# A graph attention layer whose gather adds into the pre-activation

## The chip, the cores and the metric

The kernel runs on one NeuronCore of a Trainium2 chip. Its engines run side by side and meet through semaphores: TensorE (PE; PEld is its weight load), VectorE (DVE), ScalarE (ACT), GpSimd (POOL), and SyncE (SP), which issues plain transfers. SBUF is the memory on the core, PSUM the eight banks that TensorE sums into, HBM the memory outside. The metric is the device time of one execution in microseconds.

## The reference

The program is a graph layer, an expert layer, another graph layer and another expert layer, each after a layer norm and with a residual. The change touches only the first graph layer, which is a stack of three attention layers (k = 0, 1, 2) on 1250 nodes of 512 features and 20000 edges with two attributes each:

```
for k in range(3):
    xl = x @ Wl[k] + bl[k];  xr = x @ Wr[k] + br[k]
    ef = ea2 @ We[k]                       # edges, and one loop edge per node
    m = leaky_relu(xl[src2] + xr[dst2] + ef, 0.2)
    alpha = segment_softmax(m @ att[k], dst2)
    out = segment_sum(xl[src2] * alpha[:, None], dst2) + b_out[k]
    x = relu(layernorm(out + x) * gamma[k] + beta[k])
```

The sum in brackets, `xl[src2] + xr[dst2] + ef`, is called the pre-activation below. Since alpha sums to one over the edges of a node, and xr is the same for all edges of a node, the sum of alpha times the pre-activation is the sum of alpha times xl, plus xr of the node, plus the alpha-weighted attributes times We.

## The kernel before

Nodes are cut into NT = 10 blocks of 128. Edges are sorted by destination block and padded, so that each *super* of 256 edges (two *tiles* of 128) belongs to one block; there are NSUP = 88 supers, and four of them make a *batch*. For each layer TensorE projects xl and xr of all nodes (L1030). VectorE adds the biases, puts xl with three further columns into `xlx` (row width XW = 516: 512 features, the share of att that doesn't depend on the sign, a column of ones, spare ones) and SP stores it as the table `xl_d` in HBM. xr is kept in three bf16 parts, `xr3`. The attributes' weights are kept as `wez`.

Then each node's own (loop) edge is done (`own_rows`, `own_logits`; L1380 to L1402), and then `flow(k)` runs over the supers in one order on all engines, as a loop over 12 supers with a head and a tail:

- GpSimd gathers the 128 rows of a tile from the table with an indirect transfer into one of 24 places of `ring` (L665). A place is free again when the weighted sum of the super 12 earlier is done (s_pb). The first 24 gathers run while VectorE still does the own rows.
- TensorE, step c: the pre-activation of super c without xl, in PSUM banks 0 to 2: per tile three bf16 matmuls of the one-hot rows with xr3 (L950) and one of the attributes with `wez` (L951). For each fourth tile it also adds the gathered row by a four-byte identity matmul (L954). Then the weighted sum of super c - 8 (L988, LAG = 8), two halves of 257 columns in banks 5 and 6. In steps 0, 1 and 2 of a batch also the transposed logits (L959), the masked logits (L964 to L970) and the maxima at the edges (L977) of the batch before.
- VectorE, step c: for three of four tiles adds the gathered row to the PSUM bank (L1416) and then for all tiles forms the logit, max(z, 0) times att summed along the row (L1419). In the batch's steps 0, 2, 3 also the finished logits (L1449, L1451, split L1280 to L1286), the running maxima (L1460 to L1472) and the exponents (L1478, L1480). Then it merges the weighted sum of super c - 8 into the sums in `xlx` (L1491).
- ScalarE makes the weights of a tile, exponent times one-hot: Exp of the rescaling factors (L749) after the running maxima, the exponents in three small steps (L755 to L761), and per tile an Abs and a Relu (L770, L776).

After the flow VectorE divides by the sum of weights and adds the residual (L1617 to L1623), takes the layer norm (L1259 on; gamma and beta are loaded at L497 when the last weighted sum is done) and hands the rows to the next layer's transposes (L921).

The order on each engine is the order of the program. Banks 0 to 2 are free again, before, when VectorE has read them.

Of the kernel before, what the change touches and what calls it, by code (L numbers as in the profile page):

```python
# [13 lines left out]
P = 128  # L14
# [19 lines left out]
HS = 257  # L34
STEPS_IN_BODY = 47
# [13 lines left out]
ADDS = NT + TILES * 3 // 4  # L49
# [83 lines left out]
def build(nc, a, out):  # L133
    ctx = ExitStack()
    with ctx:
# [86 lines left out]
        zr = RW[:, 0:1024].rearrange("p (b d) -> p b d", b=2)  # L222
        tmp880 = RW[:, 0:NT * NSUP].rearrange("p (n s) -> p n s", n=NT)
# [161 lines left out]
        s_zd = sem("s_zd")  # L385
        s_st = sem("s_st")
# [65 lines left out]
        def _(sp):  # L452
# [18 lines left out]
            for k in range(3):  # L471
# [148 lines left out]
        def _(pool):  # L620
# [21 lines left out]
            def gathers(k, table):  # L642
# [4 lines left out]

                def supers(i, first, count):
                    for c in range(first, first + count):
# [3 lines left out]
                        if i is not None or c >= SLOTS:  # L653
                            pool.wait_ge(s_pb, lin(i, SLOTS, NSUP * k + c - SLOTS + 1))
                        pool.sem_inc(s_pass, 1)
                        if c % BAT == BAT - 1 and (i is not None or b + 1 < BATCHES):
                            for used in range(c - 11, c - 7):
                                if used >= 0:
                                    pool.wait_ge(s_g[used % SLOTS], lin(i, 32, arrived(k, used)))
                            pool.sem_inc(s_pass, 1)  # L660
                            indices(i, b + 1, (at + 1) % 3)
                        for j in range(2):
                            u = 2 * c + j
                            index = idxr[:, UN * at + u % UN:UN * at + u % UN + 1]
                            pool.indirect_dma_start(ring[u % (2 * SLOTS)], None, table,  # L665
                                                    bass.IndirectOffsetOnAxis(ap=index, axis=0)).then_inc(s_g[c % SLOTS], 16)

                indices(None, 0, 0)
                supers(None, 0, SLOTS)
# [4 lines left out]
            for k in range(3):  # L674
# [8 lines left out]
                pool.wait_ge(s_wez, k + 1)  # L683
# [37 lines left out]
        def _(act):  # L721
# [19 lines left out]
            def flow(k):  # L741

                def step(i, c):
                    b = c // BAT
                    per, at = SLOTS // BAT, BATCHES * k + b
                    if c % BAT == 2 and c >= BAT and b <= BATCHES:
# [17 lines left out]
                    if 0 <= sup < NSUP:  # L764
# [3 lines left out]
                        for j in range(2):  # L768
                            t = 2 * sup + j
                            act.activation(wring[:, t % 4, :], iota, ACT.Abs, scale=-1.0,  # L770
                                           bias=slots[:, span(i, 2 * SLOTS, t, 1), 1:2].rearrange("p t c -> p (t c)")).then_inc(s_ab, 1)
                        for j in range(2):
# [5 lines left out]
                        last.then_inc(s_wb, 1)  # L778
                    if c % BAT == 0 and c >= BAT and b <= BATCHES:
                        act.wait_ge(s_lt, lin(i, per, at))  # L780
                        act.copy(lpT[0:3 * GT, :], bank(7, P)[0:3 * GT, :]).then_inc(s_ltc, 1)

                for c in range(SLOTS):
# [16 lines left out]
            for k in range(3):  # L800
# [17 lines left out]
                flow(k)  # L818
                root(k + 1)
# [85 lines left out]
        def _(pe):  # L905
# [28 lines left out]
            def flow(k):  # L934
# [4 lines left out]
                def preactivation(i, c):  # L939
                    n = pe.value_load(nidx[0:1, span(i, SLOTS, c, 1)], min_val=0, max_val=NT - 1)  # L940
                    for j in range(2):
                        t = 2 * c + j
                        u, b = t % (2 * SLOTS), bank(t % 3)
                        if t >= 3:
                            if t % 4 == 2:
                                pe.wait_ge(s_st, lin(i, 2 * SLOTS, COLS * k + NT + t - 3))
                            else:
                                pe.wait_ge(s_zd, lin(i, 2 * SLOTS * 3 // 4, ADDS * k + NT + (t - 3) // 4 * 3 + (t - 3) % 4 + 1))
                        for part in range(3):
                            mmul(b, onehots(i, t, 1), xr3f[:, bass.ds(n * (3 * D) + part * D, D)], start=(part == 0), stop=False)  # L950
                        last = mmul(b, eaT[:, span(i, SLOTS * 2 // 4 * P, t // 4 * P, P)], wez[:, t % 4, :], start=False, stop=t % 4 < 3)  # L951
# [3 lines left out]
                        last.then_inc(s_z, 1)  # L955
# [36 lines left out]
                def step(i, c):  # L992
                    if c < NSUP:
                        preactivation(i, c)
# [10 lines left out]

                for c in range(SLOTS):
# [14 lines left out]
            for k in range(3):  # L1021
# [59 lines left out]
                for n in range(NT):  # L1081
                    if n >= 3:
                        pe.wait_ge(s_zd, ADDS * k + n - 2)
# [4 lines left out]
                pe.wait_ge(s_zd, ADDS * k + NT)  # L1088
                flow(k)
            transposed(3 * NT, 1, 3, hin_block)  # L1090
# [160 lines left out]
        def _(dve):  # L1251
# [122 lines left out]
            def own_rows(k):  # L1374

                for n in range(NT):
                    dve.wait_ge(s_z, COLS * k + n + 1)
                    if n >= 2:
                        dve.wait_ge(s_st, COLS * k + n - 1)
                    v.tensor_tensor(zr[:, n % 2, :], bank(n % 3), xlx[:, n, 0:D], ALU.add).then_inc(s_zd, 1)  # L1380
                    dve.wait_ge(s_zd, ADDS * k + n + 1)
                    v.scalar_tensor_tensor(zr[:, n % 2, :], zr[:, n % 2, :], 0.0, att, ALU.max, ALU.mult,
# [3 lines left out]
            def own_logits():  # L1386
# [14 lines left out]
                do(v.memset(Mrun[:, 0:1], -BIG))  # L1401
                settle()  # L1402

            def flow(k):

                def logits(i, c):

                    done = COLS * k + NT + 2 * c
                    landed = arrived(k, c)
                    added = ADDS * k + NT + c // 2 * 3 + c % 2 * 2  # L1410
                    apt = 2 * SLOTS * 3 // 4

                    def add(j):
                        u = (2 * c + j) % (2 * SLOTS)
                        dve.wait_ge(s_z, lin(i, 2 * SLOTS, done + j + 1))
                        v.tensor_tensor(zr[:, j ^ (c // 2 % 2), :], bank((2 * c + j) % 3), ring[u][:, 0:D], ALU.add).then_inc(s_zd, 1)  # L1416

                    def logit(j, z):
# [537 lines left out]
```

## Time and profile before

| | us |
|---|---|
| three runs: median (lowest to highest) | 4222.98 (4219.35 to 4224.84) |
| the profiled execution | 4220.87 |
| its span, first to last instruction | 4219.0 |
| first to last weighted sum (L988) of the three layers | 616.4 to 1022.4, 1191.3 to 1598.7, 1765.0 to 2172.6 |

The profile is one execution with every engine's instructions. "Busy" is the union of an engine's instructions; the idle time before an instruction is put down to what released it ("issue": nothing that the profile shows). Times in the rows are microseconds from the span's start, means and medians of one instruction are ns. PEclk is the granted TensorE clock, 1.0 being 2.4 GHz and 0.5 being 1.2 GHz. A four-byte matmul leaves two records (two passes), so x8 of L988 are the four matmuls of one super.

### The profile page before, as it was taken

To read this page: it belongs to the slowest core of one execution; us is meant where nothing else is said; L and a number is where in the kernel's file an instruction comes from. 1 tells how busy PE (TensorE), PEld (TensorE's weight loads), DVE (VectorE), ACT (ScalarE), POOL (GpSimd) and SP (SyncE) were. 2 spreads that over 40 slices of the span, in tenths; PEclk is the share of its full clock that TensorE was granted. 3 is DMA by queue.
4 is the path that set the end of the run, shared out by engine and by line. 5 is a ranking of instruction groups with operands and counts; after the bars stand their busy time and mean duration, and the time that the engine had idled before them with its cause. 6 is when DMAs were issued, how large, how long until landed. Compare 5 with 4: busy or idle time off the path is not lost.

```text
span 4219.0 us, 51019 instructions
## 1 busy us (share of the span) xinstructions
PE 3282.4 (78%) x12714; PEld 1833.7 (43%) x12848; DVE 2298.2 (54%) x5644; ACT 1068.3 (25%) x2453; POOL 868.7 (21%) x922
## 2 busy tenths in 40 slices
PE   5106669996799997799955999995559992998998
PEld 2003325554355553355533444442336542664444
DVE  5116688887688886888871000004566327653233
ACT  0005523333033331133321111111246402650000
POOL 5770024441244431344412000001000000000000
PEclk9659989998899998999986999997879996998899
DMA  3010034442244431344426888884210102000000
GB/s 74 2 33 0 0 112 115 108 109 65 65 115 109 108 91 48 108 109 110 107 59 226 321 308 307 307 305 137 96 51 1 47 3 93 1 28 23 20 30 34
DMA packets 145472, 420.26 MB, mean 100 GB/s; under 512 B 19361, under 2 KB 24200, under 8 KB 144521
## 3 DMA queue, kind: packets, MB, share of 16 engines
q1 hardware_dynamic: 93385, 262.69, 17.0%
q0 software_dynamic: 51760, 152.37, 13.8%
q10 hardware_dynamic: 144, 3.28, 0.2%
q8 instruction: 52, 0.85, 0.1%
q14 instruction: 131, 1.07, 0.1%
HBM read 387.91 MB, written 30.19 MB: 99 GB/s over the span
## 4 chain that ended last, share of the span: by engine, by line
PE 38%; DVE 10%; issue 6%; ACT 2%; DMA 1%; POOL 1%; DVEq 0%; POOLq 0%; SPq 0%; ACTq 0%; PEldq 0%
PE PS L1122 9%; PE PS L1201 5%; PE PS L1138 4%; PE PS L1238 3%; PE PS L1245 3%; PE PS L988 3%; DVE RO L1794 2%; PE PS L950 2%; ACT RB L896 2%; PE PS L1211 2%; DVE RB L1819 1%; DVE RO L1781 1%; DVE RO L1813 1%; PE PS L954 1%; PE PS L1096 1%
## 5 line engine op out<-in xcount | busy, mean ns | idle before, releaser
L665 POOL DMA_INDIRECT XRT<-xl_d,idxr x423 | 436.5, 1032 | 474.7 <-PE PS L988 375.7
L950 PE MATMUL PS<-XRT,RO 128*128 x1521 | 428.0, 389 | 51.6 <-issue 38.0
L1201 PE MATMUL PS<-RA,RB 128*128 128x257 f32 x1600 | 401.3, 395 | 59.6 <-DVE RB L1819 55.3
L988 PE MATMUL PS<-XRT,RW 128*128 128x257 f32 x1692 | 407.9, 382 | 23.3 <-DVE RA L1491 19.4
L988 PEld LDWEIGHTS PS<-XRT,RW 128*128 128x128 f32 x1692 | 317.4, 190 | 137.8 <-issue 64.4
L1201 PEld LDWEIGHTS PS<-RA,RB 128*128 128x128 f32 x1600 | 288.5, 191 | 172.2 <-DVE RB L1819 99.9
L1738 DVE TENSOR_TENSOR RA<-XRT,PS 128x512 f32<-128x512 f32 x54 | 37.1, 688 | 413.9 <-ACT XRT L833 413.9
L1419 DVE SCALAR_TENSOR_TENSOR RW<-RW,RB 128x512 f32<-128x512 f32 x396 | 261.6, 685 | 0.0
L1491 DVE SCALAR_TENSOR_TENSOR RA<-RA,RW,PS 128x514 f32 x264 | 198.0, 750 | 98.8 <-PE PS L988 84.5
L950 PEld LDWEIGHTS PS<-XRT,RO 128*128 (+1 forms) x1584 | 147.5, 99 | 202.6 <-issue 61.7
L776 ACT ACTIVATE RW<-RW 128x128 f32<-128x128 f32 x528 | 230.4, 483 | 0.6 <-ACT RW L770 0.2
L1416 DVE TENSOR_TENSOR RW<-PS,XRT 128x512 f32<-128x512 f32 x333 | 219.3, 687 | 4.5
L1173 PE MATMUL PS<-RW,XRT 128*128 128x512 f32 x480 | 208.0, 592 | 1.6 <-ACT XRT L738 1.6
L1030 PE MATMUL PS<-RW,XRT 128*128 128x512 f32 x480 | 208.8, 597 | 0.0
L634 POOL DMA_INDIRECT slots_d<-RO x160 | 191.3, 1196 | 61.0 <-issue 43.7
L1122 PE MATMUL PS<-RW,XRT 128*128 128x512 f32 x448 | 198.3, 596 | 0.7 <-ACT XRT L827 0.7
L951 PE MATMUL PS<-RW 128*128 128x512 bf16 x509 | 197.3, 388 | 0.3 <-issue 0.2
L896 ACT ACTIVATE RB<-XRT,al 128x384 f32<-128x384 f32 (+1 forms) x240 | 156.0, 650 | 150.9 <-PE PS L1201 150.9
L770 ACT ACTIVATE RW<-cf,slots 128x128 f32<-128x128 f32 x528 | 182.3, 392 | 33.2 <-ACT RW L761 16.6
L1138 PE MATMUL PS<-XRT 128*128 128x512 f32 x432 | 190.0, 592 | 0.7 <-ACT XRT L838 0.7
L1122 PE MATMUL PS<-RA,XRT 128*128 128x512 f32 x416 | 182.9, 592 | 0.7 <-ACT XRT L827 0.7
L921 PE MATMUL PS<-cf,RA 128*128 128x128 f32 x240 | 52.5, 379 | 167.1 <-DVE RA L1275 118.5
(318 smaller groups left out, 4797.6 us busy)
## 6 DMA issues: line engine op xcount, KB each, us to landing
XRT<-in_L_ffn_w_down SPq DMA_DIRECT2D x27, 2048.0 KB, 12.1
RW<-in_L_ffn_w_gate SPq DMA_DIRECT2D x14, 2048.0 KB, 8.5
RW<-in_L_ffn_w_up SPq DMA_DIRECT2D x14, 2048.0 KB, 13.2
RA<-in_L_ffn_w_gate SPq DMA_DIRECT2D x13, 2048.0 KB, 8.8
RA<-in_L_ffn_w_up SPq DMA_DIRECT2D x13, 2048.0 KB, 13.4
XRT<-m_d SPq DMA_DIRECT2D x16, 640.0 KB, 9.0
RW<-in_L_ffn_W SPq DMA_DIRECT2D x16, 512.0 KB, 4.6
xl_d<-RA SPq DMA_DIRECT2D x6, 1290.0 KB, 6.2
```

What stands on the lines that cost most here:

```text
L665: pool.indirect_dma_start(ring[u % (2 * SLOTS)], None, table, bass.IndirectOffsetOnAxis(ap=index, axis=0)).then_inc(s_g[c % SLOTS], 16)
L776: last = act.activation(wring[:, t % 4, :], wring[:, t % 4, :], ACT.Relu, scale=Wn[:, span(i, 2 * SLOTS, t, 1)], bias=Wt[:, span(i, 2 * SL ...
L896: act.activation(wts[c % 3][:, 0:w], srow[h][:, t0:t0 + w], ACT.Exp, bias=al2[:, 3, h, n:n + 1]).then_inc(s_ee, 1)
L950: mmul(b, onehots(i, t, 1), xr3f[:, bass.ds(n * (3 * D) + part * D, D)], start=(part == 0), stop=False)
L988: last = mmul(bank(5 + half, HS), wring[:, t % 4, :], ring[t % (2 * SLOTS)][:, HS * half:HS * half + HS], start=(j == 0), stop=(j == 1))
L1030: last = mmul(bank(2 * (n % 2) + side), xT[:, c, n * P:n * P + P], w[:, c, :], start=(c == 0), stop=(c == KC - 1))
L1122: last = mmul(bank(2 * h + side), xgT[:, u, c, :], wt[:, c, 512 * h:512 * h + 512], start=(c == 0), stop=(c == KC - 1))
L1138: last = mmul(bank(7), hidT[:, c, :], wd[u][:, c, :], start=(c == 0), stop=(c == HB0 - 1))
L1173: last = mmul(bank(2 * (n % 2) + side), xTg[:, c, n * P:n * P + P], w[:, c, 512 * side:512 * side + 512], start=(c == 0), stop=(c == kc - 1))
L1201: last = mmul(bank(4 * (g % 2) + j, C + 1), wts[c % 3][:, j * P:j * P + P], hx4[:, s, h, :], start=(s == 0), stop=(s == NT - 1))
L1416: v.tensor_tensor(zr[:, j ^ (c // 2 % 2), :], bank((2 * c + j) % 3), ring[u][:, 0:D], ALU.add).then_inc(s_zd, 1)
L1419: v.scalar_tensor_tensor(zr[:, j ^ (c // 2 % 2), :], z, 0.0, att, ALU.max, ALU.mult, accum_out=Rt[:, span(i, 2 * SLOTS, 2 * c + j, 1)]).th ...
```

## The change

The gathered row is no longer added by VectorE or TensorE. TensorE forms the pre-activations three supers ahead (LEAD = 3); ScalarE copies each from its bank to the ring place; GpSimd writes the four last columns of the place (`preset`: the edge's attribute share of the logit, 0, the two attributes) and then starts the gather with an adding transfer, which adds the table's row to what lies there. VectorE forms the logit from the ring alone. The weighted sum now sums pre-activations and attributes, 258 columns a half. At the end of a layer TensorE forms xr of each node plus the summed attributes times We (`wq`, a new load of 1 MB), and VectorE takes it off. The own rows too are kept as pre-activations, in place in `xlx`.

```
+LEAD = 3
+FILLS = COLS + NT                      # HS 257 -> 258
 SP:
                 sp.wait_ge(s_pb, NSUP * (k + 1))
+                sp.dma_start(wq, a["we_final"][k].rearrange("q p d -> p q d")).then_inc(s_norm, 16)
                 for to, of in ((gamma, "L0_gnn_gamma"), (beta, "L0_gnn_beta")):
 GpSimd, flow:
+                def preset(i, c):
+                    if i is not None or c >= SLOTS:
+                        pool.wait_ge(s_pb, lin(i, SLOTS, NSUP * k + c - SLOTS + 1))
+                    pool.sem_inc(s_pass, 1)
+                    u = 2 * c % (2 * SLOTS)
+                    if u == 18:
+                        for j in range(2):
+                            pool.tensor_copy(ring[u + j][:, D:XW], pre[:, span(i, 2 * SLOTS, 2 * c + j, 1), :].rearrange("p t c -> p (t c)")).then_inc(s_preset, 1)
+                    else:
+                        region, r0 = (XRT, XW * u) if u < 18 else (RW, 1536 + XW) if u == 20 else (RB, 0)
+                        pool.tensor_copy(region[:, r0:r0 + 2 * XW].rearrange("p (t d) -> p t d", d=XW)[:, :, D:XW],
+                                         pre[:, span(i, 2 * SLOTS, 2 * c, 2), :]).then_inc(s_preset, 1)
...
-                        if i is not None or c >= SLOTS:
-                            pool.wait_ge(s_pb, lin(i, SLOTS, NSUP * k + c - SLOTS + 1))
...
+                        pool.wait_ge(s_preset, lin(i, SLOTS + 1, PRESETS * k + c + 1 + (c + 3) // SLOTS))
                         for j in range(2):
                             u = 2 * c + j
+                            pool.wait_ge(s_zc, lin(i, 2 * SLOTS, TILES * k + u + 1))
+                            pool.sem_inc(s_pass, 1)
-                            pool.indirect_dma_start(ring[u % (2 * SLOTS)], None, table, ...)
+                            pool.indirect_dma_start(ring[u % (2 * SLOTS)], None, table, ..., compute_op=ALU.add)
+                        if c + 1 < NSUP:
+                            preset(i, c + 1)
...
-                pool.wait_ge(s_wez, k + 1)
+                pool.wait_ge(s_pre, k + 1)
 ScalarE, flow:
+                def keep_pre(i, t):
+                    c = t // 2
+                    act.wait_ge(s_z, lin(i, 2 * SLOTS, FILLS * k + NT + t + 1))
+                    if t % 2 == 0 and (i is not None or c >= SLOTS):
+                        act.wait_ge(s_pb, lin(i, SLOTS, NSUP * k + c - SLOTS + 1))
+                    act.copy(ring[t % (2 * SLOTS)][:, 0:D], bank(t % 3)).then_inc(s_zc, 1)
                 def step(i, c):
+                    ahead = 2 * (c + LEAD) if c + LEAD < NSUP else None
+                    if c % BAT == 3 and ahead is not None:      # ahead of the wait for the exponents
+                        keep_pre(i, ahead); keep_pre(i, ahead + 1)
...                                                              # Exp; exponents; two Abs
+                    if c % BAT < 3 and ahead is not None:
+                        keep_pre(i, ahead)
...                                                              # two Relu
+                    if c % BAT < 3 and ahead is not None:
+                        keep_pre(i, ahead + 1)
 TensorE, flow:
                         if t >= 3:
-                            (waits for s_st or s_zd of tile t - 3)
+                            pe.wait_ge(s_zc, lin(i, 2 * SLOTS, TILES * k + t - 2))
...
-                        if t % 4 == 3:
-                            pe.wait_ge(s_g[c % SLOTS], lin(i, 32, arrived(k, c)))
-                            last = mmul(b, ident, ring[u][:, 0:D], start=False, stop=True)
                 def step(i, c):
-                    if c < NSUP:
-                        preactivation(i, c)
+                    if c + LEAD < NSUP:
+                        preactivation(i, c + LEAD)
 TensorE, after flow(k):
+                for n in range(NT):
+                    if n >= 3:
+                        pe.wait_ge(s_find, NT * k + n - 2)
+                    for b in range(3):
+                        mmul(bank(n % 3), identb, xr3[:, n, b, :], start=(b == 0), stop=False)
+                    if n == 0:
+                        ...                                      # three transposes of ew, when s_ew has come
+                        pe.wait_ge(s_norm, 48 * (k + 1))
+                        pe.wait_ge(s_esc, k + 2)
+                    mmul(bank(n % 3), ewT[:, (n // 4) * P:(n // 4) * P + P], wq[:, n % 4, :], start=False, stop=True).then_inc(s_z, 1)
 VectorE, own_logits:
+                do(v.tensor_copy(pre[:, :, 0], Eat[:, 0:TILES]))
+                do(v.memset(pre[:, :, 1], 0.0))
+                do(v.tensor_copy(pre[:, :, 2:4], slots[:, 0:TILES, 2:4]))
+                settle()
+                v.tensor_copy(xlx[:, :, D + 2:D + 4], slots[:, TILES:COLS, 2:4]).then_inc(s_pre, 1)
 VectorE, flow, logits(i, c):
-                    (three adds for two supers into zr, four logits from zr or the bank)
+                    dve.wait_ge(s_g[c % SLOTS], lin(i, 32, arrived(k, c)))
+                    for j in range(2):
+                        u = (2 * c + j) % (2 * SLOTS)
+                        dve.wait_ge(s_st, lin(i, 2 * SLOTS, done + j - 1))
+                        v.scalar_tensor_tensor(junkb[j], ring[u][:, 0:D], 0.0, att, ALU.max, ALU.mult,
+                                               accum_out=Rt[:, span(i, 2 * SLOTS, 2 * c + j, 1)]).then_inc(s_st, 1)
 VectorE, finished_logits: the addition of Eat (L1451) is gone
 VectorE, after flow(k):
+                v.tensor_tensor(ew[:, 0:NT, 0:2], xlx[:, :, D + 2:D + 4], (1 / sums), ALU.mult).then_inc(s_ew, 1)
...                                                              # ten scale-and-adds as before
+                for n in range(NT):
+                    dve.wait_ge(s_z, FILLS * k + COLS + n + 1)
+                    v.tensor_tensor(hin[:, n, :], hin[:, n, :], bank(n % 3), ALU.subtract).then_inc(s_find, 1)
+                dve.wait_ge(s_find, NT * (k + 1))
                 norm_stats(hin)
                 root_back(k + 1)
-                dve.wait_ge(s_norm, 32 * (k + 1))
+                dve.wait_ge(s_norm, 48 * (k + 1))
```

## Rows read from the trace of the kernel before

**Rows 1.** The page, busy us (share of the span) and instructions.

```profile
PE 3282.4 (78%) x12714; PEld 1833.7 (43%) x12848; DVE 2298.2 (54%) x5644; ACT 1068.3 (25%) x2453; POOL 868.7 (21%) x922
```

**Rows 2.** Windows of layer 1: us; busy PE, PEld, DVE, ACT, POOL; PEclk, DMA share, GB/s.

```profile
1191.20:1573.60 382.40, 359.91 (x1739) 217.79 (x1772) 318.48 (x910) 141.35 (x424) 161.15 (x170) 0.99 0.40 106
...
1599.60:1618.20 18.60, 0.00 (x0) 0.00 (x0) 18.08 (x42) 0.21 (x1) 0.00 (x0) 0.54 0.39 141
...
1632.50:1642.00 9.50, 9.50 (x22) 4.30 (x21) 0.94 (x3) 0.80 (x2) 4.24 (x4) 0.85 0.39 107
```

**Rows 3.** Timeline of TensorE in one batch: start, us, instruction [idle before].

```profile
1864.50 1.02 PE L954 MATMUL PS<-XRT,cf 128*128 128x512 f32 x2
...
1865.36 1.03 PE L988 MATMUL PS<-XRT,RW 128*128 128x257 f32 x4
...
1867.09 0.38 PE L964 MATMUL PS<-RO,cb 128*128 x1
...
1868.81 1.69 PE L950 MATMUL PS<-XRT,RO 128*128 x6
...
1870.55 1.68 PE L988 MATMUL PS<-RW 128*128 128x257 f32 x7
...
1878.90 1.90 PE L988 MATMUL PS<-XRT,RW 128*128 128x257 f32 x8
...
1881.12 0.59 PE L950 MATMUL PS<-XRT,RO 128*128 x2 [0.16 <-issue]
```

**Rows 4.** Waits 1191.2 to 1573.6: us in total, times, longest us.

```profile
ACT RW L749 <- DVE RW L1472: 157.8, 20, 10.1
```

**Rows 5.** Timeline of VectorE and ScalarE in it; a source line's ns min/median/max.

```profile
1871.75 0.17 DVE L1472 TENSOR_TENSOR RW<-RW 128x4 f32 x1
...
1872.13 0.21 ACT L749 ACTIVATE RW<-RW  x1 [7.46 <-DVE RW L1472]
...
1872.42 0.69 ACT L770 ACTIVATE RW<-cf,slots 128x128 f32<-128x128 f32 x2
...
1873.15 0.68 DVE L1419 SCALAR_TENSOR_TENSOR RW<-RW,RB 128x512 f32<-128x512 f32 x1
...
1875.71 0.21 ACT L755 ACTIVATE RW<-RW  x1 [1.77 <-DVE RW L1480]
...
1876.98 0.69 ACT L770 ACTIVATE RW<-cf,slots 128x128 f32<-128x128 f32 x2 [0.31 <-ACT RW L761]
...
1877.58 0.86 ACT L776 ACTIVATE RW<-RW 128x128 f32<-128x128 f32 x2
...
L730 ACT COPY XRT<-PS x50: 585/585/592, 50.2 to 3872.0; 128x512 f32<-128x512 f32 x50
```

**Rows 6.** Start of layer 1: timeline; source lines L646, L665 (ns, landing us).

```profile
1146.30 0.98 POOL L665 DMA_INDIRECT XRT<-xl_d,idxr  x1 [0.79 <-POOL idxr L646]
1147.59 0.95 POOL L665 DMA_INDIRECT XRT<-xl_d,idxr  x1 [0.30 <-issue]
...
1165.86 0.06 DVE L1401 MEMSET RW<- 128x1 f32 x1
...
L646 POOL COPY idxr<-slots x22: 188/191/569, 1145.3 to 1537.3; 128x8 int32 x18, 128x8 int32<-128x8 int32 x4
...
DMA to landing us min/median/max: 3.3/3.6/5.2
```

**Rows 7.** End of layer 1: timeline; DMA issues (KB each, median us to landing).

```profile
1598.75 0.33 SPq L497 DMA_DIRECT2D RB<-in_L_gnn_gamma  x1
...
1599.64 0.39 SPq L474 DMA_DIRECT2D RW<-in_L_gnn_Wl  x1
...
1606.86 6.03 DVE L1259 BATCH_NORM_STATS2 st<-RA 128x6 f32<-128x512 f32 x10
...
RW<-in_L_gnn_Wl SPq DMA_DIRECT2D x3, 1024.0 KB, 8.2
...
RB<-in_L_gnn_beta SPq DMA_DIRECT2D x3, 256.0 KB, 5.9
```

More of the change, by code:

```diff
@@ L33 @@
 TAIL = SLOTS * (LOOPS + 1)
-HS = 257
-STEPS_IN_BODY = 47
+HS = 258
+LEAD = 3
+FILLS = COLS + NT
+PRESETS = NSUP + (NSUP + 2) // SLOTS
+STEPS_IN_BODY = 44
 XW = D + 4
@@ L222, in build @@
         zr = RW[:, 0:1024].rearrange("p (b d) -> p b d", b=2)
+        pre = RW[:, 0:4 * TILES].rearrange("p (t c) -> p t c", c=4)
+        junkb = [r.bitcast(BF16) for r in (RB[:, 1032:1288], RT[:, 4684:4940])]
+        wq = RT[:, 0:2048].rearrange("p (q d) -> p q d", q=4)
+        ew, ewT = RT[:, 2048:2432].rearrange("p (n c) -> p n c", c=32), RT[:, 2432:2816]
         tmp880 = RW[:, 0:NT * NSUP].rearrange("p (n s) -> p n s", n=NT)
@@ L385, in build @@
         s_zd = sem("s_zd")
+        s_zc = sem("s_zc")
+        s_pre = sem("s_pre")
+        s_preset = sem("s_preset")
+        s_ew = sem("s_ew")
+        s_find = sem("s_find")
         s_st = sem("s_st")
@@ L661, in supers @@
                             indices(i, b + 1, (at + 1) % 3)
+                        pool.wait_ge(s_preset, lin(i, SLOTS + 1, PRESETS * k + c + 1 + (c + 3) // SLOTS))
                         for j in range(2):
                             u = 2 * c + j
+                            pool.wait_ge(s_zc, lin(i, 2 * SLOTS, TILES * k + u + 1))
+                            pool.sem_inc(s_pass, 1)
                             index = idxr[:, UN * at + u % UN:UN * at + u % UN + 1]
-                            pool.indirect_dma_start(ring[u % (2 * SLOTS)], None, table,
-                                                    bass.IndirectOffsetOnAxis(ap=index, axis=0)).then_inc(s_g[c % SLOTS], 16)
+                            pool.indirect_dma_start(ring[u % (2 * SLOTS)], None, table, bass.IndirectOffsetOnAxis(ap=index, axis=0),
+                                                    compute_op=ALU.add).then_inc(s_g[c % SLOTS], 16)
+                        if c + 1 < NSUP:
+                            preset(i, c + 1)
                 indices(None, 0, 0)
+                preset(None, 0)
                 supers(None, 0, SLOTS)
@@ L771, in step @@
                                            bias=slots[:, span(i, 2 * SLOTS, t, 1), 1:2].rearrange("p t c -> p (t c)")).then_inc(s_ab, 1)
+                    if c % BAT < 3 and ahead is not None:
+                        keep_pre(i, ahead)
+                    if 0 <= sup < NSUP:
                         for j in range(2):
@@ L778, in step @@
                         last.then_inc(s_wb, 1)
+                    if c % BAT < 3 and ahead is not None:
+                        keep_pre(i, ahead + 1)
                     if c % BAT == 0 and c >= BAT and b <= BATCHES:
@@ L781, in step @@
                         act.copy(lpT[0:3 * GT, :], bank(7, P)[0:3 * GT, :]).then_inc(s_ltc, 1)
+                if k == 0:
+                    act.wait_ge(s_cspill, 16)
+                for t in range(2 * LEAD):
+                    keep_pre(None, t)
                 for c in range(SLOTS):
@@ L818, in _ @@
                 flow(k)
+                act.wait_ge(s_est, k + 2)
+                act.copy(ewT, bank(4, 384)).then_inc(s_esc, 1)
                 root(k + 1)
@@ L1004, in step @@
                             maxima_at_edges(i, b)
+                for c in range(LEAD):
+                    preactivation(None, c)
                 for c in range(SLOTS):
@@ L1087, in _ @@
                          start=False, stop=True).then_inc(s_z, 1)
-                pe.wait_ge(s_zd, ADDS * k + NT)
+                pe.wait_ge(s_zd, NT * k + NT)
                 flow(k)
+                pe.wait_ge(s_zc, TILES * (k + 1))
+                for n in range(NT):
[4 more added lines that the diff above has]
+                    if n == 0:
+                        pe.wait_ge(s_ew, k + 1)
+                        for j in range(3):
+                            last = nc.tensor.transpose(bank(4)[:, j * P:j * P + P], ew[:, 4 * j:4 * j + 4, :].rearrange("p n c -> p (n c)"), ident)
+                        last.then_inc(s_est, 1)
+                        pe.wait_ge(s_norm, 48 * (k + 1))
+                        pe.wait_ge(s_esc, k + 2)
+                    mmul(bank(n % 3), ewT[:, (n // 4) * P:(n // 4) * P + P], wq[:, n % 4, :], start=False, stop=True).then_inc(s_z, 1)
             transposed(3 * NT, 1, 3, hin_block)
@@ L1940 @@
     arrays["we_rows"] = rows
+    final = np.zeros((3, 4, P, D), np.float32)
+    for q in range(4):
+        final[:, q, 32 * q:32 * q + 2] = We
+    arrays["we_final"] = final
     inner = lambda w: np.ascontiguousarray(w.reshape(KC, P, 8).transpose(1, 0, 2).reshape(P, KC * 8))
```

56 lines of the change are left out of this document (15 added, 41 removed).

## The prediction

> **What bounds the kernel now.** I read the page first: over the whole span TensorE is busiest, VectorE second, ScalarE and GpSimd far behind [rows 1]. The change touches only the three attention layers. The table of windows gives one of them: from the first weighted sum (1191.2 us) to the 80th super (1573.6 us) 382.4 us pass, 20 batches of four supers, so 19.12 us a batch; TensorE is busy 359.9 us of it at a granted clock of 0.99, VectorE 318.5, ScalarE 141.4, the DMA engines 0.40 [rows 2]. The other two layers repeat it (406.0, 407.4 and 407.6 us from first to last weighted sum, in the table).
>
> The timeline of one batch shows why. Call T the start of the masked matmuls (L964, 1867.09). TensorE then runs without a hole: masked logits 1.72 us, pre-activation of a super 1.74 (1868.81 to 1870.55), weighted sum 1.73 (1865.36 to 1867.09), identity matmul 0.86 (1864.50 to 1865.36) [rows 3]. A batch has two identity matmuls. ScalarE is idle in between: 157.8 us of the stretch it waits for L1472, the running maxima [rows 4]. So TensorE sets the pace; its idle 22.5 us in these 20 batches I put down to waits for VectorE, which is busy 83% of them.
>
> **Steady state.** Removed from TensorE: two identity matmuls a batch, 1.72 us. From VectorE: six adds of a batch, so the waits for it should go. Added: ScalarE copies each pre-activation to the ring, 0.585 us by a copy of the same form [rows 5], eight a batch. I count 0.50 each, since ScalarE begins an instruction before the one ahead has ended (a pair of Abs lasts 0.69, the Relu begins after 0.60).
>
> TensorE alone would need 359.9/20 - 1.72 = 16.28 us a batch. But what is late next is ScalarE, because the copies stand in its order between the steps of a chain:
> - T to the end of L1472 on VectorE: 1871.92 - 1867.09 = 4.83 [rows 3, 5]. These instructions stay.
> - ScalarE: 0.21 to its Exp, 0.29 to Abs, Abs pair 0.60, **copy 0.50**, Relu pair 0.86 [rows 5]; **three copies 1.50** (the second of this step, both of the next, which stand ahead of the wait for the exponents); weights chain 1875.71 to 1876.98, 1.27; Abs 0.60, Relu 0.86. Sum 6.69: weights ready at T + 11.52.
> - TensorE: weighted sum and transposed logits 1878.90 to 1881.12, 2.22; pre-activation 1.74; weighted sum 1.73 [rows 3]. That is the next T: 11.52 + 5.69 = 17.2.
>
> In that time TensorE without the stall would reach the same weighted sum at T + 10.9 (1.72 + 3 x 1.74 + 2 x 1.73, and an allowance of 0.5 for the maxima), so it waits 0.6 for ScalarE. I add 0.2 for the clock, which stays at 0.99: 17.4. Gain: 20 x (19.12 - 17.4) = **34.4 us a layer**. VectorE keeps the two logits of 0.68 [rows 5] and the merge, and has slack. TensorE's banks are released by copies that lie four tiles back and are done in time.
>
> **Start of a layer.** Before, 24 gathers run ahead while VectorE still works on the own rows (first at 1146.30, a pitch of 0.95 + 0.30 [rows 6]). Now they need the preset, and that needs the own logits, whose last instruction is at 1165.86. I allow 1.2 us for the four short instructions added there, then 0.19 for the preset copy and 0.79 to the first gather: 1168.1. GpSimd is the bound from here: two gathers of 1.25, one copy 0.19 and 0.3 around it, 3.0 a super. Super 6 is issued at 1168.1 + 18 + 1.25 and lands 3.6 later, at 1191.0 [rows 6]; logits and exponents 1.7, ScalarE 2.7 [rows 5]: first weighted sum at about 1195.6, not 1191.2. Cost **4.4 us a layer**. TensorE's three supers ahead (5.2 us) lie beside this. VectorE's two waits that move ahead (table stored, bias added) are over by then: the gathers need both and run at 1146.30.
>
> A rule speaks against this term. One of 22 index copies on GpSimd took 0.569 us where the median is 0.191 [rows 6]. The Trainium skill, SBUF — State Buffer, section Who interferes with whom, says that a VectorE instruction with two SBUF inputs blocks a GpSimd instruction that reads SBUF until it ends; the new logit has two such inputs each time. By it seven presets would cost 0.38 more each, 2.6 us a layer, and the total would be 4185; I give that one chance in three within the forecast, since one copy in 22 shows it.
>
> **End of the flow.** The last three steps have no pre-activation. One of them (1.74) lies on the chain above; of the others I count 1.3: **-3.0 us**, between 0 and -5.2.
>
> **End of a layer.** Here time is added and nothing hides it. SP issues the new 1 MB load ahead of gamma and beta (gamma at 1598.75), and TensorE's first fill waits for all three. Today beta lands 5.9 us after its issue, and with one more megabyte (Wl, 8.2 after its issue at 1599.64) the same 1.5 MB are in at 1607.8 [rows 7]; I take that. Then ten rows, in order on one engine: a four-byte matmul of 0.86 each, and 27 identity matmuls of 0.217 (eight a pre-activation of 1.74; those of row 0 run early): 8.6 + 5.9 = 14.5. The granted clock is near half there, 1.2 of 2.4 GHz (0.54 in 1599.6 to 1618.2), and of the 9.5 us of dense work from 1632.5 on 2.85 ran at half (mean 0.85 [rows 2]): 1.4 more. Drain 0.2, last subtraction 0.69: 1624.6. The statistics today start at 1606.86 [rows 7]: **+17.8 us**. VectorE's ten scale-and-adds, the transposes of the attribute sums with their copy (all need only the last merge) and nine subtractions lie beside it. Wl and Wr land some 3 us later behind the new load, long before they are wanted. Bounds: 14 (the load lands with the sums, the clock stays up) to 31 (half speed throughout).
>
> **Sum.** -34.4 + 4.4 - 3.0 + 17.8 = -15.2 a layer, -45.6 for three. The profiled execution took 4220.87 us (span 4219.0), the median is 4222.98, 2 us above; I take the difference from the median: **4177 us**.
>
> **The unknown: the adding transfer.** No row shows one. A plain gather keeps the 16 engines busy 0.40 x 382.4 / 160 = 0.96 us a tile [rows 2]. Below, it costs the same and no less, since the same rows move; above, three times that, 2.9, if every row is fetched, read back and written one after the other. Its issue on GpSimd lies between today's 0.95 [rows 6] and twice that. GpSimd now waits for each tile's copy, with the next preset and gather queued behind; VectorE's logits are who would wait. I take the gather's own price, because between copy and logit there are three supers, some 13 us, against a landing of 3.6, and at twice the price (1.9 a tile) it is still under the 2.2 us that a tile has in a batch of 17.4.
>
> The Trainium skill, DMA: Bandwidth & Descriptors, section Rules for kernel authors, says that an accumulating DMA reads its destination and writes it later. Three crossings of 264 KB at that page's ceiling of 435 GB/s would be an estimated 1.8 us a tile, so by the page the sum stays and the third rival below is less likely; no row here shows it.
>
> **Rivals.**
> - *TensorE stays the bound* (10%). For: it is busy 94% now. Against: the chain above. 16.28 + 0.2 a batch gains 52.6, a layer -33.4: 4123.
> - *ScalarE eats the gain* (17%). Each copy has its own waits; at 0.75 instead of 0.50 the four on the chain add 1.0, 18.4 a batch, gain 14.4: +4.8 a layer, 4237. For: its order has no slack there. Against: it starts two Abs, each with its own operands from a register, 0.3 apart.
> - *The adding transfer sets the pace* (25%), the slower side. Place: 16 DMA engines or their descriptors, eight tiles a batch. It binds from 2.2 us a tile and loses from 2.27 (160 X = 382.4 - 19.2). At 2.5: 20.0 a batch, 17.6 more, 14 at the start (14 tiles, 1.0 more than GpSimd's pace), with the other terms +50.8 a layer, 4375; at 2.9 over 4600. For: the engines are already at 0.40 with half the reads. Against: slack of a factor 2.3.
> - That the change does nothing to the pace is the second rival; it can't keep the end of the layer from growing.
>
> **Chances.** Forecast 48% (own range 4150 to 4215), the others as above. 0.2% is 8.4 us, about what a measurement can tell from no change. Faster: 45 of the 48, 10 and 4 of the 17, 59%; within: 3 and 5, 8%; slower: 8 of the 17 and 25, 33%. Range 4115 to 4400: it leaves out the low end of the first rival (4%) and the transfer above 2.6 us (15%).
>
> **What would show it.** In the changed profile: batch period (distance of transposed logits) near 17.4, with TensorE waiting for ScalarE's Relu once a batch; ScalarE busy about two thirds of a flow (7.1 + 8 x 0.585 in 17.4); a gather's landing under 6 us and DMA share under 0.9; the first weighted sum 30 us after the last own logit, where there are 25; between last weighted sum and statistics 26 us where there are 8. Wrong it is if GpSimd's next gather or VectorE's logit waits for a landing in every super, if the period is over 18.3, or if the fills start before 1605 on this scale.

## The result, and the profile after

The changed kernel takes **4327.3 us** (median of 4 runs, 4324.3 to 4337.4); the kernel before took 4223.3 beside it. The ratio is 1.0252, 95% interval 1.0233 to 1.0271: 104 us slower, where 46 us less were forecast. The profiled execution has a span of 4322.5 us.

Two lines of the page of the changed kernel answer to [rows 1] (busy us, share, instructions) and to the gathers' queue (packets, MB, share of 16 engines; 51760 packets and 13.8% before, for the same 152.37 MB):

```profile
PE 3303.7 (76%) x12742; PEld 1824.7 (42%) x12743; DVE 2079.9 (48%) x5233; ACT 1321.1 (31%) x2984; POOL 1260.7 (29%) x1207
...
q0 software_dynamic: 85552, 152.37, 24.1%
```

VectorE lost 218 us and ScalarE gained 253, as planned. TensorE didn't get lighter, because the ten rows at each layer's end ate what the flow saved. GpSimd is the surprise: 392 us more, of which 294 are the gathers themselves (840.6 us in place of 546.3).

The windows of layer 1 of the changed kernel, from its first weighted sum, answer to [rows 2]: 20 batches, the rest of the flow, the end of the layer (columns as there).

```profile
1244.90:1628.60 383.70, 340.21 (x1677) 205.69 (x1677) 245.22 (x775) 212.95 (x578) 284.85 (x261) 0.97 0.77 110
1628.60:1651.80 23.20, 16.15 (x79) 11.35 (x79) 8.28 (x20) 9.56 (x29) 0.00 (x0) 0.98 0.00 1
1651.80:1677.10 25.30, 17.68 (x53) 7.42 (x51) 15.24 (x26) 1.76 (x2) 0.00 (x0) 0.87 0.44 146
```

20 batches take 383.7 us as they took 382.4, though TensorE works 20 us less in them. GpSimd is busy 284.85 instead of 161.15, the DMA engines 0.77 instead of 0.40. By stages of layer 1, before and after:

| stage | forecast | before | after | difference |
|---|---|---|---|---|
| first fill to first weighted sum | +4.4 | 28.7 | 47.5 | +18.8 |
| 20 batches | -34.4 | 382.4 | 383.7 | +1.3 |
| rest of the flow | -3.0 | 25.1 | 23.2 | -1.9 |
| last weighted sum to statistics | +17.8 | 8.1 | 25.3 | +17.2 |
| sum | -15.2 | | | +35.4 |

Three layers make +106, and +104 were measured. The end came as forecast; the steady part and the start did not. GpSimd's timeline at the start of layer 1 (start, us, instruction, idle before) shows what a super costs there, beside [rows 6]:

```profile
1202.99 1.57 POOL L692 DMA_INDIRECT XRT<-xl_d,idxr  x1 [0.80 <-ACT XRT L778]
1204.87 1.56 POOL L692 DMA_INDIRECT XRT<-xl_d,idxr  x1 [0.30 <-issue]
1205.84 0.80 POOL L671 COPY XRT<-RW 128x8 f32<-128x8 f32 x1
1207.43 1.56 POOL L692 DMA_INDIRECT XRT<-xl_d,idxr  x1 [0.80 <-ACT XRT L778]
1209.30 1.55 POOL L692 DMA_INDIRECT XRT<-xl_d,idxr  x1 [0.30 <-issue]
1210.26 1.24 POOL L671 COPY XRT<-RW 128x8 f32<-128x8 f32 x1
1212.29 1.56 POOL L692 DMA_INDIRECT XRT<-xl_d,idxr  x1 [0.80 <-ACT XRT L778]
```

The adding transfer is issued in 1.56 us, the plain one in 0.95; the pitch of a pair is 1.87, was 1.25. The record of the preset copy shows 0.80 and 1.24 us, but it overlaps the gather ahead of it: the first copy begins 0.97 us into the gather and ends 0.21 behind it (1206.64 against 1206.43). The next gather then starts 0.80 us later; in the flow this gap is mostly 0.85, and the waits put it down to the preset. A super costs 4.44 and 4.86 us here, and 4.75 from pair to pair in the flow: four make 19.0, beside a measured batch period of 19.2. The source line's view gives the same over 300 us of the flow (ns min/median/max, first and last start):

```profile
L692 POOL DMA_INDIRECT XRT<-xl_d,idxr x97: 1550/1561/2062, 1259.5 to 1547.4; - x97
```

The order by which GpSimd works off its supers is my theory, **T1**. Rivals: **R1**, the 16 engines or the landing (5.1 us now, 3.6 before); **R2**, ScalarE's copies.

### The profile page after: what moved, and what is told of

Read it like the earlier page. It is cut to its first block, busy times and chain, and to the rows that moved or that the text cites. A ratio compares the mean times of both kernels' runs of the same rounds, so it can differ in the third digit from the quotient of the medians.

```text
span 4322.5 us, 53010 instructions
## 1 busy us (share of the span) xinstructions
PE 3303.7 (76%) x12742; PEld 1824.7 (42%) x12743; DVE 2079.9 (48%) x5233; ACT 1321.1 (31%) x2984; POOL 1260.7 (29%) x1207
## 3 DMA queue, kind: packets, MB, share of 16 engines
q0 software_dynamic: 85552, 152.37, 24.1%
q1 hardware_dynamic: 94969, 265.84, 16.8%
## 4 chain that ended last, share of the span: by engine, by line
PE 45%; issue 16%; DVE 15%; POOL 12%; DMA 5%; ACT 4%; DVEq 1%; POOLq 1%; ACTq 0%; SPq 0%; PEldq 0%
PE PS L1183 9%; PE PS L1262 5%; PE PS L1199 4%; PE PS L1033 4%; POOL slots_d L646 4%; POOL XRT L692 4%; PE PS L1299 3%; PE PS L1306 3%; PE PS L1077 3%; PE PS L999 3%; DVE RO L1844 2%; PE PS L1113 2%; DMA XRT<-xl_d,idxr 2%; ACT RB L948 2%; PE PS L1272 2%
## 5 line engine op out<-in xcount | busy, mean ns | idle before, releaser
L692 POOL DMA_INDIRECT XRT<-xl_d,idxr x423 | 676.8, 1600 | 247.8 <-issue 93.7
L999 PE MATMUL PS<-XRT,RO 128*128 x1584 | 462.6, 403 | 79.1 <-issue 40.1
L1033 PE MATMUL PS<-XRT,RW 128*128 128x258 f32 x1692 | 427.9, 395 | 46.4 <-DVE RA L1533 41.5
L778 ACT COPY XRT<-PS 128x512 f32<-128x512 f32 x423 | 239.0, 575 | 293.9 <-PE PS L1000 293.0
L1533 DVE SCALAR_TENSOR_TENSOR RA<-RA,RW,PS 128x516 f32 x264 | 198.2, 751 | 185.6 <-PE PS L1033 144.1
L1478 DVE SCALAR_TENSOR_TENSOR RB<-XRT,RB 128x512 bf16<-128x512 f32 x222 | 155.0, 698 | 258.3 <-DMA XRT<-xl_d,idxr 202.2
L1000 PE MATMUL PS<-RW 128*128 128x512 bf16 x528 | 211.7, 401 | 0.0
L646 POOL DMA_INDIRECT slots_d<-RO x160 | 191.5, 1197 | 61.0 <-issue 43.7
L658 POOL COPY idxr<-slots 128x8 int32 (+1 forms) x66 | 55.6, 843 | 464.1 <-DVE RA L1467 464.1
L885 ACT ACTIVATE XRT<-PS 128x512 f32<-128x512 f32 x54 | 32.3, 598 | 509.3 <-PE PS L1183 509.3
```

Source lines behind the costliest of these rows:

```text
L646: pool.indirect_dma_start(slots_d, bass.IndirectOffsetOnAxis(ap=sci[0:EP, 8 * h + j:8 * h + j + 1], axis=0), scr[0:EP, 32 * h + 4 * j:32 * ...
L778: act.copy(ring[t % (2 * SLOTS)][:, 0:D], bank(t % 3)).then_inc(s_zc, 1)
L1033: last = mmul(bank(5 + half, HS), wring[:, t % 4, :], ring[t % (2 * SLOTS)][:, HS * half:HS * half + HS], start=(j == 0), stop=(j == 1))
```

## Experiments on the changed kernel

Each names its edit against the changed kernel, or against the run that it builds on; ratios are against the kernel before on the same chip.

**Plain gather.** `e1_plain`

```diff
-    bass.IndirectOffsetOnAxis(ap=index, axis=0), compute_op=ALU.add)
+    bass.IndirectOffsetOnAxis(ap=index, axis=0))
```

> The changed kernel with the plain gather in place of the adding one (left out: the gathered row overwrites the pre-activation and the preset columns; everything else runs as it is). Theory T1, GpSimd's order of two adding transfers and one preset copy sets the pace: the issue falls from 1.56 us to about 0.95, a super on GpSimd from 4.8 us to about 3.6, so a batch of four from 19.2 to the 17.4 of ScalarE's chain (20 batches, -34 us a layer) and the run of 8 supers ahead of the first weighted sum by some 9 us a layer: about 4200 us (4185 to 4230). Rival R1, the 16 DMA engines' work on the adding transfer: the same time, with the engines' share back from 0.79 to about 0.40, so this run does not part it from T1. Rival R2, ScalarE's six copies in the chain set 19.2 us a batch whatever the transfer costs: the steady part stays, only the start gains, about 4300 us.

Measured 4194.4 us, ratio 0.9934 (0.9917 to 0.9951). The first and third layer run at about 17.0 us a batch; flows are 367, 381 and 362 us against 406, 407 and 404. The second layer's flow still has VectorE's stop of 3.0 to 3.5 us a round, which the run with presets on VectorE shows below. The start falls from 47.5 to 39.0. R2 is out: ScalarE copies the same tiles here. GpSimd's waits for ScalarE's copies say which of the two is late (1250 to 1550 us: in total, times, longest), first in the changed kernel and then in this one; up to some 0.85 us of each is the usual gap behind a preset:

```profile
POOL XRT L692 <- ACT XRT L778: 12.5, 16, 1.6
```

```profile
POOL XRT L692 <- ACT XRT L777: 97.3, 43, 6.7
```

So with adding gathers GpSimd hardly ever waits for ScalarE, and with plain ones it does. The preset copies differ too. The source line's view (ns min/median/max, first and last start), first of the changed kernel and then of this one, between 1250 and 1550 us:

```profile
L671 POOL COPY XRT<-RW x47: 782/797/1300, 1257.4 to 1548.4; 128x8 f32 x46, 128x8 f32<-128x8 f32 x1
```

```profile
L671 POOL COPY XRT<-RW x48: 188/199/548, 1251.6 to 1535.6; 128x8 f32 x45, 128x8 f32<-128x8 f32 x3
```

The copy's record lasts 0.20 us behind a plain gather and 0.80 behind an adding one. In both runs the median copy ends 0.21 us behind the gather, so 0.6 of the 0.80 lie inside the adding gather's own 1.56 us, and the copy itself costs no more. What stretches single copies is VectorE. The copy that starts at 1210.26 has two logits beside it; this is the second, and the copy ends with it, at 1211.50:

```profile
1210.78 0.68 DVE L1478 SCALAR_TENSOR_TENSOR XRT<-XRT,RB 128x512 bf16<-128x512 f32 x1
```

In layer 1, 32 of the 80 preset copies that follow a gather end 0.3 us or more behind it, all 32 some 0.03 us behind the end of a logit. With the plain gather 11 of 80 do, 9 of them behind a logit. The price is small, 0.13 us a super on average in the changed kernel (1250 to 1550 us).

**Half the bytes.** `e2_half`

```diff
-    pool.indirect_dma_start(ring[u % (2 * SLOTS)], None, table, ...
+    pool.indirect_dma_start(ring[u % (2 * SLOTS)][:, 0:XW // 2], None,
+        table.rearrange("n (h c) -> (n h) c", h=2), ...
```

> The changed kernel with the adding transfer over 258 of the 516 columns (left out: the other half of each row isn't added; the table is read as half rows): as many transfers, as many rows, half the bytes. T1, the issue on GpSimd sets the pace: issue stays at 1.55 us, the time within 10 us of 4327. R1, the DMA engines' work on the bytes sets the pace: their share falls from 0.79 to about 0.45, landing from 5.1 us to under 4, and the time to about 4200 us. R2: 4327.

Measured 4311.2 us, ratio 1.0217 (1.0200 to 1.0234): 16 us less. The window 1250 to 1550 us of this run (columns as above) has the engines at 0.44 instead of 0.79, and landing fell to 3.9 us:

```profile
1250.00:1550.00 300.00, 266.52 (x1320) 162.97 (x1344) 194.28 (x620) 171.55 (x464) 227.29 (x213) 0.98 0.44 57
```

The second layer's flow stays at 407.3. R1 falls as what sets the pace: half the engines' work and a landing near the old one leave that flow as it was, and it asked for some 127 us. T1 had allowed 10. The 16 us lie in the start (2 to 2.5 us a layer, beside a landing shorter by 1.2) and in the flows of the first and third layer (4 and 7 us); why these two got shorter wasn't tried.

**Presets on VectorE.** `e3_dve_preset`

```diff
 GpSimd, supers:
-    if c + 1 < NSUP:
-        preset(i, c + 1)
 VectorE, step:
     merge(i, c - LAG)
+    if c + SLOTS - LAG < NSUP:
+        preset(i, c + SLOTS - LAG)
```

> The whole computation, with the preset copies on VectorE (four supers ahead, behind each merge) in place of GpSimd, which keeps only the adding transfers. T1: a super on GpSimd falls from 4.8 us to two pitches of 1.87, 3.75 us, a batch to 15.0, below the 17.4 of ScalarE's chain, which then sets the pace: -34 us a layer in the steady part and -8 at the start, about 4205 us (4185 to 4240), faster than the kernel before. R1, the DMA engines or the landing set the pace: within 15 us of 4327. R2, ScalarE's copies: the steady part stays, the start gains, about 4305.

Measured 4252.3 us, ratio 1.0077 (1.0060 to 1.0094): 75 us less, where T1 gave 122. The third layer did what T1 said (16.9 to 17.5 us a batch, flow 368.9), the second didn't (399.7). VectorE's timeline there, at the end of a round of its loop over 12 supers:

```profile
1344.26 0.17 DVE L1462 COPY XRT<-RW 128x8 f32 x1
1349.49 0.16 DVE L1487 SCALAR_TENSOR_TENSOR RW<-RW,XRT 128x3 f32 x1 [5.07 <-issue]
```

Behind the loop's jump VectorE stands 5.07 us and waits for nothing that the profile shows; the next batch's logits wait behind it. This comes once a round, 3.9 to 5.1 us in the second layer, 2.8 to 4.0 in the first, never in the third, which runs the same body.

**The load issued early.** `e4_early`

```diff
-    sp.wait_ge(s_pb, NSUP * (k + 1))
+    sp.wait_ge(s_pb, NSUP * (k + 1) - 4)
     sp.dma_start(wq, ...
...
+    sp.wait_ge(s_pb, 3 * NSUP)
     sp.dma_start(X[:, 0:NT - 1, :], ...
```

> The whole computation, with the load of the four weight rows (wq), gamma and beta at the end of a layer issued four supers before the last weighted sum, when their places in the ring are already free. If the fills at the end of a layer wait for that load (25.2 us from the last weighted sum to the statistics): 3 to 5 us a layer less, about 4315 us. If TensorE's ten fills and VectorE's subtractions alone set the end: within 4 us of 4327.

Measured 4318.3 us, ratio 1.0235 (1.0218 to 1.0252). From the last weighted sum to the statistics 20.9 us pass instead of 25.2, so 4.3 of the 17 were the wait for the load. It shows in the end of layer 1 of the changed kernel, in the timelines of TensorE and VectorE (start, us, instruction, idle before) beside [rows 7]: the first product of the new rows stood 5.43 us behind beta.

```profile
1659.78 2.07 PE L1150 MATMUL PS<-XRT 128*128 128x512 f32 x2 [5.43 <-DMA RB<-in_L_gnn_beta]
...
1676.34 0.69 DVE L1673 TENSOR_TENSOR RA<-RA,PS 128x512 f32<-128x512 f32 x1 [0.82 <-PE PS L1150]
1677.06 1.29 DVE L1320 BATCH_NORM_STATS2 st<-RA 128x6 f32<-128x512 f32 x2
```

From the first product on the ten rows take 16.6 us to the last subtraction; that part stays here.

**VectorE's loop written out.** `e12_after_unroll` alone, and `e6_unroll` with the two edits before it:

```diff
-    for c in range(SLOTS):
-        step(None, c)
-    with dve.Fori(0, LOOPS) as i, S.loop(i, LOOPS, STEPS_IN_BODY):
-        for c in range(SLOTS, 2 * SLOTS):
-            step(i, c)
-    for c in range(TAIL, NSUP + LAG):
+    for c in range(NSUP + LAG):
         step(None, c)
```

> The changed kernel with VectorE's straight loop and nothing else. T1, GpSimd's order of transfers and presets sets the pace of the flow in all three layers: within 10 us of 4327. The rival from the last runs, the stop behind VectorE's jump (3.5 to 4.1 us, five times, in the second layer alone): the second layer's flow shorter by 20 us, about 4305 us or below.

Measured 4322.1 us, ratio 1.0246 (1.0229 to 1.0263): 5 us less, flows 406, 401 and 408. (The stops in the changed kernel's trace are 3.1 to 3.7 us, not 3.5 to 4.1.) So the jump didn't set the changed kernel's pace. With it gone VectorE waits for gathers instead (waits of this run, 1250 to 1550 us: in total, times, longest), which arrive when GpSimd gets to them:

```profile
DVE RB L1478 <- DMA XRT<-xl_d,idxr: 72.8, 36, 2.7
```

> The whole computation: presets on VectorE and the early load of the last two runs together, and VectorE's loop over seven rounds of 12 supers written out as straight code. In the run with presets on VectorE the third layer's flow took 368.9 us, the second's 399.7 and the first's 381.1; VectorE stood 3.9 to 5.1 us behind its loop's jump in the second layer, once in 12 supers, 2.8 to 4.0 us at the same place in the first, and not in the third. If those stops make the difference: all three flows near 369, -43 us, and -13 for the early load: about 4196 us (4185 to 4215). If straight code is brought in no faster than the jump's target (the stops only move): about 4240.

Measured 4173.4 us, ratio 0.9892 (0.9876 to 0.9909), below the expected range. All three flows are 359 to 364 us. The window over 20 batches of its layer 1, 16.8 us each:

```profile
1191.70:1527.84 336.14, 319.65 (x1646) 200.73 (x1677) 246.39 (x857) 212.56 (x578) 262.51 (x176) 0.99 0.89 125
```

TensorE is busy 95% of it: now it is the bound. The engines run at 0.89 with the full adding transfers, which speaks once more against R1. Against `e12_after_unroll`, presets off GpSimd and the early load together give 149 us, of which the early load is 13 by the changed ends: the preset copies and what they hold up on GpSimd cost the changed kernel about 136.

**xr taken off in the flow.** `e7_xr_ahead`

```diff
+    if c < NT:
+        settle()
+        for m in range(3 * c, 3 * c + 3):
+            n = m % NT
+            do(v.scalar_tensor_tensor(hin[:, n, :], xr3[:, n, m // NT, :], -1.0, hin[:, n, :], ALU.mult, ALU.add))
...
-    for b in range(3):
-        mmul(bank(n % 3), identb, xr3[:, n, b, :], start=(b == 0), stop=False)
```

> As the run with the straight loop, and xr taken off hin by VectorE in the first ten steps of the flow (30 operations on 128x512, 0.66 us each, between the logits, where VectorE waits for the gathers), so that the fills at the end hold only the product ewT x wq, one a node, over six banks. If VectorE's waits at the start hide the 20 us: 5 us a layer less at the end (from the last weighted sum to the statistics 20.9 to about 16), about 4180 us (4168 to 4195). If they don't: +20 us a layer at the start, about 4240.

Measured 4161.5 us, ratio 0.9862 (0.9846 to 0.9879), a little below the expected range. The end falls from 20.9 to 14.7 us; two of the 6 us a layer come back at the start.

**The first eight supers gathered plainly and early.** `e10_first_plain`

```diff
+    early = i is None and c < FIRST
+    if not early:
         pool.wait_ge(s_preset, ...)
...
-    compute_op=ALU.add
+    compute_op=ALU.bypass if early else ALU.add
 VectorE, for c < FIRST:
+    for t in (2 * c, 2 * c + 1):
+        dve.wait_ge(s_z, FILLS * k + NT + t + 1)
+        v.tensor_tensor(ring[t][:, 0:D], bank(t % 3), ring[t][:, 0:D], ALU.add).then_inc(s_zc, 1)
```

> The whole computation: as the run with xr taken off in the flow, and the first 8 supers of a layer gathered plainly and early, as the kernel before does, with VectorE adding the pre-activation from PSUM to the landed row (and the preset to its columns); from the ninth super on the adding transfer. xr is taken off in one operation a step. Now 46 us pass from a layer's first fill to its first weighted sum, in the kernel before with the straight loop 28. If the run of 8 adding transfers on GpSimd makes the difference: 46 falls to about 30, -16 us a layer, about 4115 us (4105 to 4135), under the 4149 of the kernel before with the straight loop. If VectorE's additions (16 of 0.69 us beside 16 logits of 0.69) or the ninth super's transfer take its place: -8 us a layer, about 4138; if the start is set elsewhere: 4161.

Measured 4131.1 us, ratio 0.9790 (0.9774 to 0.9806), the fastest here. First fill to first weighted sum is 33 to 35 us, neither 46 nor 30; the flows of the second and third layer grew by 5 and 7, and why wasn't tried.

## Experiments on the kernel before

**VectorE's loop written out.** `e8_before_unroll`, the diff of `e12_after_unroll` on the kernel before.

> The kernel before with VectorE's loop written out as straight code, nothing else. Its batches go 18.12, 19.7, 19.7 us in turn, and VectorE stands 2.8 us behind its loop's jump in all three layers. If that jump, and not TensorE's work, makes the 1.6 us above 18.12: 10 batches a layer fall to 18.1, -16 us a layer, about 4175 us. If TensorE's work sets the pace, as the prediction has it: within 8 us of 4223.

Measured 4149.4 us, ratio 0.9830 (0.9813 to 0.9846). Batches run at 17.76, 17.76 and 18.3 in turn. Its 20 batches of layer 1, beside the first line of [rows 2]:

```profile
1169.20:1529.11 359.91, 353.95 (x1748) 218.44 (x1781) 312.63 (x915) 142.64 (x424) 158.93 (x170) 1.00 0.43 112
```

They take 22.5 us less, and TensorE's idle time falls from 22.5 to 6.0 us. I had seen that idle time and put it down to VectorE being busy with its adds; most of it was the stop behind VectorE's jump (2.3 to 2.5 us by the trace of before, not 2.8).

**The adding transfer alone.** `e9_before_add` with the loop, `e11_unroll_add` with straight code.

```diff
+    add = ALU.add if i is not None or c >= SLOTS else ALU.bypass
-    bass.IndirectOffsetOnAxis(ap=index, axis=0))
+    bass.IndirectOffsetOnAxis(ap=index, axis=0), compute_op=add)
```

> The kernel before with its gathers from the 13th super of a layer on made adding ones (changed: they add to the row that the slot still holds, so the sums are of other numbers; the same instructions run). The price of the adding transfer by itself. T1: issue 0.95 to 1.56 us, a super on GpSimd two pitches of 1.87 and 0.3, about 4.05 us, 16.2 a batch, still below the 19.1 of this kernel's flow: the time within 8 us of 4223, with the engines' share near 0.8. R1, the DMA engines or the landing set the pace of the changed kernel: the flow gets longer here too, over 4260 us.

Measured 4269.4 us, ratio 1.0118 (1.0101 to 1.0135): 50 us more, where T1 had none and R1 asked for a time over 4260. T1 doesn't say all about the adding transfer. The waits of VectorE at its jump (1250 to 1560 us; kernel before, then this one):

```profile
DVE RW L1449 <- issue: 12.0, 5, 2.5
```

```profile
DVE RW L1451 <- issue: 16.7, 5, 4.1
```

> The kernel before with VectorE's straight loop and with adding transfers from the 13th super of a layer on (changed: they add to the row that the slot still holds). The adding transfer cost 49 us in the kernel before, where the stop behind VectorE's jump grew from 2.8 to about 4.2 us. If it costs by that stop alone: within 8 us of 4149. If the transfers' work on the engines slows the flow also without it: 4165 to 4190.

Measured 4157.1 us, ratio 0.9855 (0.9838 to 0.9871): 8 us more than without the adding, at the edge of what was expected. So some 42 of the 50 us need the jump, and what is left for R1 in this kernel is 8. The stop itself grew by only 0.8 us (2.4 to 3.2 on average), 12 us in 15 rounds; how the rest of the 42 comes of it stays open.

## Why the prediction was wrong

The step that failed is the price of the adding transfer ("I take the gather's own price") and with it the term of GpSimd ("one copy 0.19 and 0.3 around it, 3.0 a super"), which stands at the start of a layer only; the steady state has no term for GpSimd. Where nothing else holds it, a super takes GpSimd 4.47 us (1321.50 to 1325.97 in layer 1, for one): of the 1.5 above the 3.0, 1.2 are the two longer issues and 0.3 the gap in which the next gather waits for the preset.

- **Steady state.** TensorE's relief was right: 1.72 us a batch were taken off, and with VectorE's loop written out in both kernels it is busy 17.70 us a batch before and 15.98 after (`e8_before_unroll`, `e6_unroll`). "TensorE alone would need ... 16.28", and with the obstacles gone it runs at 16.8; ScalarE's chain was put at 17.2 and is no longer than 16.8. But GpSimd needs 4.75 us a super where 3.0 were counted, 19.0 a batch against 17.4, and the whole gain went there. Without the adding the flows of the first and third layer are 367 and 362 us (the second, with the jump, 381); without the presets on GpSimd and the jump all three are 359 to 364.
- **The bound of before.** TensorE did bound it, but at 18.0; 1.1 of the 19.1 us were VectorE's jump, whose stop the waits list as "issue".
- **Start.** The path was right (seven supers on GpSimd, then landing and weights), the price wrong. The first gather came 5.6 us behind the first fill, 5.5 by the forecast; then six supers took 28.0 us for 18 (+10.0), the pair +0.6, the landing +1.5, and 2.4 came on ScalarE: four copies stand in its order ahead of the weights, so that the exponents which VectorE has ready at 1239.57 are taken up at 1242.35. In all +18.8, not +4.4.
- **End of the flow and of the layer.** -1.9 for -3.0 and +17.2 for +17.8: both terms held, the load's wait among them (product of the first row at 8.0 us behind the last weighted sum, 9.1 forecast).
- **The rivals.** The slower side was named, with the adding transfer as its cause, but in the wrong place: "16 DMA engines or their descriptors", from 2.2 us a tile. The engines' work is 0.77 x 383.7 / 160 = 1.85 us a tile, under that point, and they had room. I had bounded the issue on GpSimd by twice 0.95 and then didn't add it up: at that bound the term of 3.0 becomes 4.6, past the 4.35 us that a super has in a batch of 17.4. (This rival's "over 4600" is 4584 by its own terms.)
- **The two rules.** The estimate of 1.8 us a tile from the Trainium skill (DMA: Bandwidth & Descriptors, three crossings by Rules for kernel authors at the ceiling in Specifications) agrees with the 1.85 measured, in part by luck: a third of it is 0.6, and a plain gather keeps the engines busy for 0.96. Against that the adding one costs 1.9 times as much, not three times, and none of this says what GpSimd pays. By the rule of the Trainium skill on VectorE's two SBUF inputs (SBUF — State Buffer, Who interferes with whom) a logit holds up a preset copy, and the trace agrees: in layer 1 of the changed kernel every copy that ended 0.3 us or more behind its gather, 32 of 80, ended with a logit. At the start it cost 1.5 us over the copies of seven supers, where the prediction had put 2.6 on it; it is a small part of what was missed.
- **What was to show it.** Landing under 6 us and a share under 0.9 both held in a kernel that got slower: signs of a resource that didn't bind. The sign that told was the batch period, 19.2 us against the stated limit of 18.3.

## What to carry to other kernels

Before work is given to an engine that looks idle, sum its whole order for one round of the loop, issue and gap and neighbour, with the new instruction at its dearest bound, and set that beside the round's length. Look at idle time marked "issue" behind a loop's jump on the engine that hands on the chain: writing out one loop was worth 1.7% of the old kernel. A gain seen after such repairs is to be held against the old kernel with the same repair: the change with four repairs (4161.5 us) is still 12 us slower than the old kernel with one (4149.4), and only the early plain gathers bring it ahead (4131.1).

## What the runs showed of the hardware

- An adding indirect transfer of 128 rows of 516 four-byte numbers is issued in 1.56 us (0.95 plain), also at half the columns. A small GpSimd copy behind it shows a record of 0.80 us instead of 0.20, because the record begins 0.97 us into the transfer; it ends 0.21 us behind it in both cases.
- Where a VectorE logit with two SBUF inputs was already running, the GpSimd copy ended with the logit: up to 0.72 us behind the gather ahead of it instead of 0.21 (32 of 80 copies of layer 1).
- With adding gathers the queue makes 85552 packets where 51760 were, for the same 152.37 MB counted; the engines' share rises from 0.42 to 0.79 (1250 to 1550 us) and a gather lands in 5.1 us (3.6).
- VectorE stood 2.3 to 5.1 us behind the jump of a loop of 12 supers in some layers and not in others, with the same body; straight code showed no such stop. What makes it long in one layer and absent in another wasn't tried.
